# A four-layer metaformer on one core: units of two MoEs in pairs, skip additions and padding moved, keep-warm matmuls added

### What does this kernel compute?

```python
# MoE 0 and MoE 2 (L0_ffn, L2_ffn): 8 experts of width 64, top 2
probs = softmax(tokens @ router_w.T); rw, re = top_k(probs, 2); rw /= rw.sum()
combine = zeros((N, 8)).at[arange(N)[:, None], re].set(rw)
out = tokens                                   # the skip
for e in range(8):
    h = gelu(tokens @ w1[e] + b1[e])
    out = out + combine[:, e:e+1] * (h @ w2[e] + b2[e])
t = t + out                                    # tokens = layernorm(t)

# L1_conv: four groups of 16 channels, each with its dilation d in (1, 2, 4, 8)
tp   = pad(map, d)                             # zeros around the image
attn = softmax(sum_c(q * unfold(k, d)) * SCALE)     # over 9 taps
out  = sum_taps(attn * unfold(v, d))
```

### What does the change do?

1. TensorE takes the units of MoE 0 and 2 in pairs: `first(k+2)`, `first(k+3)`, `spread(k)`, `spread(k+1)`, then a `turn_back` where one is due, then `turned_second(k-2)`, `turned_second(k-1)`. ScalarE's `copy_out` moves behind unit k % 4 == 3.
2. `spread` and the bias matmul use all 128 rows: `cT` and `b2s` are 128 rows high, cleared once at the start by GpSimd, and the selector is read with its zero rows (the host's pack already holds zeros there).
3. The skip goes to VectorE, in four instructions `add_skip` inside the unit loop, in place in `res`; `with_skip` is gone from GpSimd. The constants that VectorE computes in MoE 0's loop move to units 4, 6, 8 and 9.
4. GpSimd's scaling and splitting of `convw` and `cbT` waits for the end of MoE 0's routing (`b2_ready`).
5. The padding is cleared by eight smaller memsets, only where each dilation reads it, after the first projection of the attention (`kv1_out`).
6. Two groups of keep-warm matmuls: 8 ahead of the shifts, 10 ahead of L1439.
7. The two reductions L1041 and L1046 become four additions each.

```diff
-        cT = sb("cT", [32, NT * P], fp16)
-        b2s = sb("b2s", [16, 2, 64], fp16)
+        cT = sb("cT", [P, NT * P], fp16)
+        b2s = sb("b2s", [P, 2, 64], fp16)
...
+            nc.gpsimd.memset(cT[:, :], 0.0).then_inc(S["consts_set"], 1)
+            nc.gpsimd.memset(b2s[:, :, :], 0.0).then_inc(S["consts_set"], 1)
...
-            with_skip(0)
+            pool.wait_ge(S["b2_ready"], 1)
             scale_weights(["convw", "cbT"])
             weight_lows(["convw", "cbT"])
-            pool.wait_ge(S["second_out"], chunks * units[0])
-            for x in (0, PADX + NT):
-                nc.gpsimd.memset(kvx[:, :, x:x + PADX, :, :].rearrange("p r x a c -> p r (x a c)"), 0.0)\
-                    .then_inc(S["pads_set"], 1)
+            pool.wait_ge(S["kv1_out"], 1)
+            for i, d in enumerate(DILS):
+                for x in (PADX - d, PADX + NT):
+                    nc.gpsimd.memset(kvx[:, :, x:x + d, :, 16 * i:16 * i + 16], 0.0).then_inc(S["pads_set"], 1)
...
-            with_skip(2)
...
-                        if k >= 6 and (k - 6) % units[m] == 0:
-                            copy_out(m, (k - 6) // units[m])
+                        if k >= 7 and k % units[m] == 3:
+                            copy_out(m, k // units[m] - 1)
...
-                                           1 / CSCALE, base[:, t, :], ALU.mult, ALU.add).then_inc(S["acc_in"], 1)
+                                           1 / CSCALE, res[:, t, :], ALU.mult, ALU.add).then_inc(S["acc_in"], 1)
+                def add_skip(c):
+                    t = slice(4 * c, 4 * c + 4)
+                    V.tensor_tensor(res[:, t, :], res[:, t, :], xn[:, t, :], ALU.add).then_inc(S["skip_added"], 1)
...
-                    if m == 0 and 3 <= k < 7:
-                        constants[k - 3]()
-                    if k in (8, 12):
-                        residual(k // 4 - 2)
+                    if k == 1:
+                        add_skip(0)
+                    if k == 3:
+                        add_skip(1)
+                    if k == 5:
+                        add_skip(2)
+                    if k == 7:
+                        residual(0)
+                        add_skip(3)
...
+                    if k == 11:
+                        residual(1)
...
-            dve.wait_ge(S["pads_set"], 2)
+            dve.wait_ge(S["pads_set"], 8)
...
-                    seq(V.tensor_reduce(ls[:, :].rearrange("p (i g) -> p i g", i=4),
-                                        le[:, :, :, :].rearrange("p i t g -> p i g t"), AX, ALU.add))
+                    seq(V.tensor_tensor(part, le[:, :, 0:3, :], le[:, :, 3:6, :], ALU.add))
+                    seq(V.tensor_tensor(part, part, le[:, :, 6:9, :], ALU.add))
+                    seq(V.tensor_tensor(sums, part[:, :, 0, :], part[:, :, 1, :], ALU.add))
+                    seq(V.tensor_tensor(sums, sums, part[:, :, 2, :], ALU.add))
...
-            seq(V.tensor_reduce(stk[:, :, 48:64], pool_prod[:, :].rearrange("p (t x c) -> p x c t", t=9, c=16), AX,
-                                ALU.add))
+            seq(V.tensor_tensor(row3, row3, pool_prod[:, 768:1536], ALU.add))
+            seq(V.tensor_tensor(row3, row3, pool_prod[:, 1536:2304], ALU.add))
+            seq(V.tensor_tensor(row3[:, 0:256], row3[:, 0:256], row3[:, 256:512], ALU.add))
+            seq(V.tensor_tensor(stk[:, :, 48:64], row3[:, 0:256].rearrange("p (x c) -> p x c", c=16),
+                                row3[:, 512:768].rearrange("p (x c) -> p x c", c=16), ALU.add))
...
-                    T.matmul(bank[4 + k % 2][:, :], sel[:, P * un:P * un + P], cT[0:2 * E, 512 * c:512 * c + 512],
+                    T.matmul(bank[4 + k % 2][:, :], K["sel0_rows"][:, P * un:P * un + P], cT[:, 512 * c:512 * c + 512],
...
-                    for k in range(N + TURNED_LAG):
-                        if early_units <= k + ahead < N:
-                            first(k + ahead)
+                    for k in range(0, N + 2, 2):
+                        if early_units <= k + 2 < N:
+                            first(k + 2)
+                            first(k + 3)
                         if k < N:
                             spread(k)
-                        j = k - TURNED_LAG
-                        if j >= 0:
-                            turned_second(j)
-                            if j > U and j % U == 1:
-                                turn_back(j // U - 1)
+                            spread(k + 1)
+                        if k >= 6 and k % U == 2:
+                            turn_back(k // U - 1)
+                        if k >= 2:
+                            turned_second(k - 2)
+                            turned_second(k - 1)
...
+            keep_warm(8, unused=5)
             pe.wait_ge(S["kv1_in"], 8)
...
+            keep_warm(10, unused=3)
             pe.wait_ge(S["logit_product"], 4)
```

More of the change, by code:

```diff
@@ L103, in metaformer @@
             K[name] = packs["half"][0:rows, at:at + cols]
+        at, _, cols = where["sel0"]
+        K["sel0_rows"] = packs["half"][0:P, at:at + cols]
         WH, WL = {}, {}
@@ L767, in residual @@
                     dve.wait_ge(S["acc_T"], done + 1)
[L768 to L769 removed]
+                    dve.wait_ge(S["skip_added"], done + 1)
                     t = slice(4 * c, 4 * c + 4)
```

28 lines of the change are left out of this document (17 added, 11 removed).

### Where does the old version spend its time?

How to read it: one execution, slowest core, us unless ns; L and a number is a source line. 1 busy time by engine, 2 the same in 40 slices (tenths; PEclk the granted TensorE clock), 3 DMA queues, 4 the chain that set the end, 5 groups by cost and what they waited for, 6 DMA issues and landing times.

```text
span 500.4 us, 9065 instructions
## 1 busy us (share of the span) xinstructions
PE 371.1 (74%) x3258; PEld 194.8 (39%) x3258; DVE 422.6 (84%) x1512; ACT 210.6 (42%) x398; POOL 141.9 (28%) x127
## 2 busy tenths in 40 slices
PE   2848669947797656799997993880369969448996
PEld 1434423314236523356664662260133323114554
DVE  4788987598979988879999999888885497897997
ACT  1642024412401121478885883330034434217994
POOL 1720040040000000078885884011020003711552
PEclk9978779977887858799998997777579987559999
DMA  8700000000000000000000000000000000100000
GB/s 351 298 1 0 1 1 2 0 2 0 0 0 1 0 1 1 0 2 4 1 3 1 2 3 2 0 1 1 0 2 0 1 0 9 27 9 2 12 14 22
DMA packets 2860, 9.73 MB, mean 19 GB/s; under 512 B 512, under 2 KB 1152, under 8 KB 2688
## 3 DMA queue, kind: packets, MB, share of 16 engines
q1 hardware_dynamic: 1296, 5.21, 2.6%
q10 hardware_dynamic: 1008, 3.42, 1.7%
q0 software_dynamic: 512, 0.53, 0.5%
HBM read 8.63 MB, written 0.52 MB: 18 GB/s over the span
## 4 chain that ended last, share of the span: by engine, by line
DVE 32%; PE 17%; issue 7%; ACT 1%; DVEq 0%; ACTq 0%
DVE res L805 13%; PE bank L1232 3%; PE bank L1261 2%; DVE hx L1131 2%; PE bank L1196 2%; PE bank L1233 2%; DVE bst L616 2%; DVE rs L1116 1%; DVE rs L1130 1%; PE bank L1522 1%; PE bank L1520 1%; PE bank L1287 1%; DVE xt L601 1%; DVE kvx_mem L815 1%; DVE xn L632 1%
## 5 line engine op out<-in xcount | busy, mean ns | idle before, releaser
L1196 PE MATMUL bank<-xs 128*128 128x512 f16 x242 | 76.8, 486 | 61.0 <-DVE bst L616 56.0
L326 POOL TENSOR_TENSOR kvx_mem<-kvx_mem 128x512 f16<-128x512 f32 x64 | 74.0, 1159 | 120.7 <-ACT kvx_mem L459 120.7
L805 DVE SCALAR_TENSOR_TENSOR res<-bank,rp,res 128x64 f32<-128x64 f32 x384 | 83.4, 291 | 2.2
L1196 PEld LDWEIGHTS bank<-xs 128*128 128x128 f16 x242 | 28.1, 120 | 105.4 <-DVE bst L616 57.6
L1261 PE MATMUL bank<-w_high,kvx_mem 128*128 128x64 f16 x768 | 58.4, 194 | 2.3 <-POOL kvx_mem L326 1.7
L1261 PE MATMUL bank<-w_low,kvx_mem 128*128 128x64 f16 x768 | 58.1, 194 | 0.0
L1261 PEld LDWEIGHTS bank<-w_high,kvx_mem 128*128 128x128 f16 x768 | 50.8, 98 | 13.8 <-POOL kvx_mem L326 2.0
L1232 PE MATMUL bank<-xs,w_high 128*128 128x512 f16 x128 | 51.5, 402 | 4.6 <-DVE kvx_mem L815 4.6
L377 ACT ACTIVATE xt<-xn 128x256 f16<-128x256 f32 x32 | 11.6, 417 | 101.4 <-DVE xn L634 101.4
L1261 PEld LDWEIGHTS bank<-w_low,kvx_mem 128*128 128x128 f16 x768 | 49.0, 98 | 7.1 <-issue 0.3
L1233 PE MATMUL bank<-xs,w_low 128*128 128x512 f16 x128 | 51.3, 400 | 0.0
(11 more groups left out here) (310 smaller groups left out, 723.9 us busy)
## 6 DMA issues: line engine op xcount, KB each, us to landing
kvx_mem<-in_m SPq DMA_DIRECT2D x1, 2560.0 KB, 13.7
pack_l<-in_l ACTq DMA_DIRECT2D x1, 898.5 KB, 18.6
kvx_mem<-in_m SPq DMA_DIRECT2D x1, 768.0 KB, 18.5
pack_c<-in_c ACTq DMA_DIRECT2D x1, 648.0 KB, 5.7
pack_l<-in_l SPq DMA_DIRECT2D x1, 586.5 KB, 15.4
pack_x<-in_x SPq DMA_DIRECT2D x1, 512.0 KB, 5.5
pack_half<-in_half ACTq DMA_DIRECT2D x1, 512.0 KB, 7.7
pack_c<-in_c ACTq DMA_DIRECT2D x1, 512.0 KB, 14.0
```

Source lines behind the costliest of these rows:

```text
L326: nc.gpsimd.tensor_tensor(gl[:, n % DEPTH, :], gw[:, n % DEPTH, :], gh[:, n % DEPTH, :], ALU.subtract).then_inc(S["unit_low_pool"], 1)
L805: last = V.scalar_tensor_tensor(res[:, x, :], bank[4 + j % 4][:, 64 * t:64 * t + 64], rp[:, x, e:e + 1], res[:, x, :], ALU.mult, ALU.add)
L1196: T.matmul(bank[unused][:, :], xs[:, 0:P], xs[:, 0:512], start=True, stop=True)
```

### How fast was the old version?

| | us |
|---|---|
| median of 3 executions | 502.57 |
| profiled execution, its own time | 502.17 |
| its span in the profile | 500.4 |
| VectorE busy | 422.6 (84%) |
| TensorE busy | 371.1 (74%) |
| ScalarE busy | 210.6 (42%) |
| GpSimd busy | 141.9 (28%) |

### Faster or slower?

Faster: a run takes 3.7% less time than it did.

The changed kernel takes 483.44 us (median of four runs, 481.58 to 488.73) where the kernel before took 502.81 on the same chip (four runs, 501.96 to 504.11): a ratio of 0.963 with a 95% interval of 0.955 to 0.971. The forecast was 485.9, in a range of 482.5 to 491. The profiled execution is the 481.58 one, with a span of 479.7; against the 500.4 of before that is 20.7 us less, where the sum had 16.3. So the direction and most terms held, and 4.4 us more than the sum have to be found. The profiled execution is the fastest of the four; by the medians (502.81 - 483.44 = 19.4) it would be about 3.

A forecast was written before the change was run, and what follows sets the result against it. The prediction took a chain of waits between VectorE, GpSimd and TensorE as the bound, TensorE setting the unit loop's pace. Terms 5.96 + 4.89 + 4.28 + 1.2 = 16.3 off 502.17 gave 485.9 us, range 482.5 to 491.

The forecast's parts named there:

- The stalls: VectorE held by GpSimd: `low` gains 3.81 us ahead of MoE 0, 2.15 ahead of MoE 2; L592 gains 4.89.
- Rival C: Moved weights hold VectorE again at its `cT` copy or first products and skips: up to 489.6 us; chance 0.06.
- rival D: The small padding memsets cost by the run, so VectorE waits ahead of L990: 508 us; chance 0.03.
- Together 2.34: Gain in each unit loop, MoE 0 and 2, product 0 through 13: 1.36 turns, 0.18 bias, 0.80 last product.
- the 0.4 for the skips: Charge for VectorE's skips and constants in MoE 0's unit loop, set between 0 and 1.43 us.
- the term of 4.28: Gain from pairing units in MoE 0 and 2: 2.34 + 2.34 - 0.4 us; ends -2.9 and 6.
- The turn of "2.54": TensorE's time for a pair of units in the unit loop, 2.54 us against 2.88 for two units before.
- The start gives nothing: In the unit loop, `spread(3)` waits for product 1, so product 4 comes when it came before.
- Rival B: Pairs gain nothing in the unit loop, with a turn of 2.94 us: 490.2 us; chance 0.15.
- The reductions: Attention: L1046's 4.03 us becomes four additions, 1.2 gained (ends 0.9 and 1.3); L1041's saving taken as 0.
- Keep-warm: Attention: a higher clock does not quicken L1439, VectorE's 2.60 us wait stays; 0 taken, ends 2.6 gained, 1.5 lost.
- Rival A: In the attention, L1439 quickens with the high clock and VectorE's 2.60 us wait goes: 483.3 us; chance 0.08.

The follow-up runs named there:

- the contiguous layout: Changed kernel with the attention's four products that TensorE sums written by channel, so identity matmuls read 384 elements in a row; median 483.75 us, ratio 0.959.
- the unedited kernel's second profile: Changed kernel run again without any edit; median 484.59 us of six runs, ratio 0.961; the profiled run took 485.81.
- Two variants with part of the stall (3.58 and 3.05): Changed kernel with the skip back on GpSimd beside `low` (488.00 us), and with only the weights' scaling and splitting back beside `low` (484.70 us).

### Why was the prediction right, and where not?

**The stalls: right.** 3.81, 2.15 and 4.89 were predicted and measured at their marks, 10.85 in all. Put back, the causes at `low` brought back 2.15 + 1.62 = 3.77 in MoE 0 and 2.15 in MoE 2; the memsets brought back only 2.29 of the 4.89, so their cost in the kernel before is read from its one profile. The moved weights cost nothing, as taken: they ran from 75.28 to 78.33, beside VectorE's copy of `cT` at 0.68. Rival C is out. The padding's eight memsets took 2.77 where 2.5 was estimated, and stayed hidden; rival D is out.

**The units: right mechanism, mis-sized.** "Together 2.34" for each loop measured 3.28 in MoE 0 and 3.27 in MoE 2; the 0.4 for the skips was nothing. So the term of 4.28 is 6.55. Three steps failed. The turn of "2.54" is 2.41: its five steps between full-row matmuls take 1.09 instead of 1.15, and the two `turned_second` 1.01 (81.83 to 82.84) instead of 1.07; against the 2.88 of two units that makes 0.47 in each of four turns and not 0.34, 0.52 in all. The bias and `turn_back` at two places shrank from 0.57 to 0.41 each, 0.14 more than the 0.18 taken. "The start gives nothing" was wrong by 0.24: product 4 started 4.47 behind product 0 before (86.47) and 4.23 now (81.79). The end, 0.80 for product 13 behind product 12, measured 0.85. Rival B (a turn of 2.94) is out; the weights of full-row `spread` are loaded ahead, as the row of PEld at 83.50 shows. One sentence of the Trainium skill ("TensorE: Matmul & The Clock Gate", section "The mechanism") lets a weight load overlap running matmuls only where the row groups differ; the same section also allows it for what it calls the background weight buffer. The row at 83.50, a full-row load while a full-row matmul runs, disagrees with that sentence; which buffer it went to, no run here shows.

**The reductions: 1.2 became 1.5 in the first profile.** The tap sum gave 1.17. The denominators' 0.32 was to be swallowed by the wait for TensorE's value sums, "whose start does not move". It was not in the first profile, where that wait fell to 0.23: the value sums took 13.86 instead of 14.48. That belongs to the run: they took 13.67 to 14.96 in kernels with the same keep-warm, with waits from none to 1.25.

**Keep-warm: right.** The wait went from 2.60 to 2.50, and from 2.50 to 2.60 without. Rival A is out: the stride, not the clock, makes L1467 slow. In the contiguous layout it took 7.12 at a granted clock of 0.76, against 11.29 at 0.85. The prediction's 0.60 and 0.65 for one instruction come from counting in the earlier trace rows also those that a window cuts; from start to start it is 0.69 in both, so "equal pitch" was right.

**What was in no term: the clock.** Ahead of MoE 0's product 0 the gain is 0.76 above the stall's, ahead of MoE 2's 1.31; against it stand 0.13, 0.34 and 0.31 elsewhere, and 0.08 more comes behind the last mark. The net is 1.4. With the 0.3 of the value sums, 2.27 for the units and 0.4 for the attention it makes up the 4.4.

For the 1.31 the unedited kernel's second profile shows the cause, since there the change's own kernel loses 1.2 in that place. The 0.34 belongs to the first profile too: from `normed` to the first logit product it has 15.95, the second 15.60, and the kernel before 15.61. The 0.13 and 0.31 lie within what the changed kernels differ by at these marks.

The 0.76 is not shown to be chance. From `low` to product 0, the stall of `low` itself taken off, twelve profiles of the changed kernel and its variants have 12.37 to 12.48, and the only profile of the kernel before 13.14. There TensorE waited 2.42 us while `low` was held, its clock was at 1.2 GHz from 71.7 to 76.0 (granted 0.50), the keep-warm matmuls behind took 3.18 instead of 2.75, and the transposes of the routing came right behind them, where now they wait 1.60 for VectorE; so 0.40 of the 0.76 stand at VectorE's wait for them (1.08 against 0.68). Two variants with part of the stall (3.58 and 3.05) did not lose this. Whether it was an effect of the full stall, and so of the change, or of that execution, is open.

**Luck, and a width too small.** The median, 483.44, lies closer to rival A's 483.3 than to the forecast, but not for A's reason, since the wait was still 2.50. And the prediction took 1 us as what a measurement can tell: over ten runs the changed kernel spans 481.3 to 488.7. The forecast's last sentence named the clock, but put it behind MoE 0, where the second profile lost 2.24 ahead of it, and gave it no width; the range up to 491 covered it for other reasons.

### What carries over to other kernels?

An instruction far above its usual price beside another engine's work can be costed straight from the trace, by the same instruction where that neighbour is idle; three such stalls came out to 0.1 us, though one of them cost only half when it was put back. Work on two-input additions on GpSimd is best put where VectorE reads PSUM, and plain memsets where VectorE does not multiply a single SBUF operand. Alternating matmul forms is a cost for each change of form, so group like with like, and give a small-row matmul the full rows if its neighbours have them. Where a program spreads over 1.5% by its clock, compare mark to mark.

### What did the hardware show beyond that?

A VectorE multiplication of 128x8 elements was held 5.05 us by two memsets in the kernel before, and 2.45, about one of them, with the same memsets in the changed kernel. GpSimd suffers in its turn: the scaling of the weights took 1.49 beside `low` and 1.04 beside the copy out of PSUM. Sixteen matmul instructions that read 384 columns with a step of eight took 11.3 us, 0.69 from start to start at 1.2 and at 2.4 GHz, where the same in a row took 0.64 and 0.32; at 288 columns the strided ones took 8.54, so they cost by the column. VectorE's products written with a step of 384 elements took 5.47 for eight instructions of 384 elements, where six value products of the same size, written eight in a row, took 2.89; that the step of the write is the reason is likely, but was not tried by itself.
